# A diagonal loaded as 16 long rows and placed on its partitions by TensorE

### What is the reference?

```python
# x [5120, 64], adj [5120, 5120], diag_u [2048], diag_i [3072], float32
h = maximum(layernorm(x), 0)
u = par_u[0] * par_u[1] * (diag_u[:, None] * h[:2048] @ W_u) + h[:2048]
i = par_i[0] * par_i[1] * (diag_i[:, None] * h[2048:] @ W_i) + h[2048:]
e = concatenate([u, i])
g = adj @ (adj.T @ e)
out = x + layernorm(g) * ln_gamma + ln_beta + h
```

### What does the change do?

`diag` is no longer loaded in pieces of 16 and 24 floats for each of 128 partitions. The two vectors go to 16 partitions, 128 and 192 floats each, as the first two loads of ScalarE's queue. GpSimd makes eight 16x128 matrices of ones and zeros (`place`, in a part of `work` that panel 1 overwrites later). TensorE multiplies each by the matching columns and sums in PSUM, 16 matmuls in all, in place of one of two warm-up matmuls and ahead of its first transposes. ScalarE copies the result to `diag` ahead of its first Square. The loads of panel 1 wait for the placing.

```diff
+        diag_rows = sb("diag_rows", [P // 8, T, 8])
+        place = work[0:P // 8, 1, 0:2, :].rearrange("a t w -> a (t w)").rearrange("a (q p) -> a q p", q=8)
+        diag_part = diag_rows[:].rearrange("a t q -> a (t q)")
...
             for u in range(2 * QUADS):
                 load_first(u)
 
+            sp.wait_ge(diag_placed, 1)
             for p in range(1, PANELS):
...
         def _(pool):
+            nc.gpsimd.memset(place, 0.0).then_inc(place_step, 1)
             nc.gpsimd.memset(eps[:], EPS).then_inc(eps_ready, 1)
...
             pool.dma_start(par_row[0:1, 1, :], row_of(par_i)).then_inc(par_in, 16)
+            pool.wait_ge(place_step, 1)
+            nc.gpsimd.affine_select(out=place, in_=place, compare_op=ALU.not_equal, fill=1.0, base=0,
+                                    pattern=[[1, 8], [-1, P]], channel_multiplier=8).then_inc(place_step, 1)
             nc.gpsimd.memset(ones, 1.0).then_inc(ones_ready, 1)
...
             pool.wait_ge(par_ready, 1)
-            pool.wait_ge(diag_in, 2 * 16)
+            pool.wait_ge(diag_ready, 1)
...
         def _(act):
+            act.dma_start(diag_part[:, 0:8 * TU], diag_u.rearrange("(a n) -> a n", a=P // 8)).then_inc(diag_in, 16)
+            act.dma_start(diag_part[:, 8 * TU:8 * T], diag_i.rearrange("(a n) -> a n", a=P // 8)).then_inc(diag_in, 16)
             act.wait_ge(cleared, 1)
             act.dma_start(w_two[0:D, 0, 0:D], W_u).then_inc(w_u_in, 16)
-            act.dma_start(diag[:, 0:TU], diag_u.rearrange("(p t) -> p t", t=TU)).then_inc(diag_in, 16)
-            act.dma_start(diag[:, TU:T], diag_i.rearrange("(p t) -> p t", t=TI)).then_inc(diag_in, 16)
             act.dma_start(w_two[0:D, 1, 0:D], W_i).then_inc(w_i_in, 16)
...
+            act.wait_ge(diag_placed, 1)
+            nc.scalar.copy(diag[:], v_sum[0][:, 0:T]).then_inc(diag_ready, 1)
             square(0)
...
             pe.wait_ge(warm_ready, 1)
-            for _ in range(2):
-                nc.tensor.matmul(spare[0][:], warm[:, 0:P], warm, start=True, stop=True)
+            nc.tensor.matmul(spare[0][:], warm[:, 0:P], warm, start=True, stop=True)
+
+            pe.wait_ge(diag_in, 2 * 16)
+            pe.wait_ge(place_step, 2)
+            for first, tiles in ((0, TU), (TU, TI)):
+                for q in range(8):
+                    last = nc.tensor.matmul(v_sum[0][:, first:first + tiles], place[:, q],
+                                            diag_part[:, 8 * first + tiles * q:8 * first + tiles * q + tiles],
+                                            start=q == 0, stop=q == 7)
+            last.then_inc(diag_placed, 1)
             pe.wait_ge(ident_ready, 1)
...
             def add_quads(s, first, end):
+                if s == 0 and first == 0:
+                    pe.wait_ge(diag_ready, 1)
                 for q in range(first, end):
```

More of the change, by code:

```diff
@@ L129, in build @@
         diag_in = sem("diag_in")
+        place_step = sem("place_step")
+        diag_placed = sem("diag_placed")
+        diag_ready = sem("diag_ready")
         norm_in = sem("norm_in")
```

### What did one profiled run look like?

How to read it: one execution, slowest core, us unless ns; L and a number is a source line. 1 busy time by engine, 2 the same in 40 slices (tenths; PEclk the granted TensorE clock), 3 DMA queues, 4 the chain that set the end, 5 groups by cost and what they waited for, 6 DMA issues and landing times.

```text
span 380.2 us, 12554 instructions
## 1 busy us (share of the span) xinstructions
PE 369.2 (97%) x5802; PEld 222.6 (59%) x5802; DVE 284.1 (75%) x336; ACT 69.4 (18%) x177; POOL 54.9 (14%) x87
## 2 busy tenths in 40 slices
PE   8989999999999999999999999999999999999993
PEld 5644456676665466456645654674566456456982
DVE  6998979794699099639936990996399269849756
ACT  5620320500050005002300500050022005001121
POOL 6749400100010001001000100010010001001055
PEclk9999999999999999999999999999999999999998
DMA  8999999969795898789597958988795989920012
GB/s 243 351 344 351 386 386 387 383 215 386 278 387 173 320 359 307 270 276 390 187 388 281 388 181 308 366 296 278 280 391 176 393 279 386 382 102 2 5 45 97
DMA packets 60868, 108.40 MB, mean 285 GB/s; under 512 B 2544, under 2 KB 14064, under 8 KB 60816
## 3 DMA queue, kind: packets, MB, share of 16 engines
q1 hardware_dynamic: 59952, 107.22, 79.5%
q10 hardware_dynamic: 736, 0.32, 0.3%
q0 software_dynamic: 128, 0.07, 0.1%
HBM read 106.29 MB, written 1.31 MB: 283 GB/s over the span
## 4 chain that ended last, share of the span: by engine, by line
PE 87%; SPq 5%; DVE 4%; DMA 2%; issue 0%; ACT 0%; DVEq 0%
PE rest_sum L752 39%; PE h_sum L786 33%; PE rest_sum L805 7%; SPq L238 4%; DMA work<-adj_dram 2%; DVE work L533 2%; PE rest_sum L731 2%; PE rest_sum L839 2%; PE h_sum L839 2%; PE h_sum L805 1%; SPq L234 1%; PE rest_sum L850 0%; DVE xr L688 0%; DVE h_acc L569 0%; DVE fin L642 0%
## 5 line engine op out<-in xcount | busy, mean ns | idle before, releaser
L533 DVE STREAM_TRANSPOSE work<-work 128x1024 f32<-128x1024 f32 x200 | 227.4, 1205 | 69.3 <-PE rest_sum L752 67.7
L752 PE MATMUL rest_sum<-work,e 128*64 128x256 f32 x1440 | 157.6, 380 | 0.0
L752 PEld LDWEIGHTS rest_sum<-work,e 128*64 128x64 f32 x1440 | 102.6, 137 | 58.2 <-issue 7.7
L786 PE MATMUL h_sum<-work,v_rep 32*64 32x512 f32 x2304 | 127.0, 588 | 0.0
L786 PEld LDWEIGHTS h_sum<-work,v_rep 32*64 32x64 f32 x2304 | 54.6, 132 | 65.7 <-issue 59.7
L446 ACT COPY v_rep<-v_t 32x256 f32<-32x256 f32 x68 | 27.4, 403 | 215.6 <-DVE v_t L547 199.0
L341 POOL COPY v_rep<-v_t 32x256 f32<-32x256 f32 x36 | 14.4, 399 | 295.4 <-DVE v_t L547 266.2
L805 PE MATMUL rest_sum<-work,v_rep 32*64 32x256 f32 x896 | 26.0, 377 | 0.2 <-DVE work L533 0.2
L805 PEld LDWEIGHTS rest_sum<-work,v_rep 32*64 32x64 f32 x896 | 20.1, 131 | 5.6 <-DVE work L533 3.0
L731 PE MATMUL rest_sum<-work,e 128*64 128x256 f32 x160 | 19.0, 384 | 0.9 <-DMA work<-adj_dram 0.9
L731 PEld LDWEIGHTS rest_sum<-work,e 128*64 128x64 f32 x160 | 10.7, 136 | 8.0 <-DMA work<-adj_dram 2.0
(11 more groups left out here) (93 smaller groups left out, 149.6 us busy)
## 6 DMA issues: line engine op xcount, KB each, us to landing
work<-adj_dram SPq DMA_DIRECT2D x90, 1024.0 KB, 11.3
work<-adj_dram SPq DMA_DIRECT2D x20, 512.0 KB, 8.9
xr<-x_dram SPq DMA_DIRECT2D x5, 256.0 KB, 4.7
out_dram<-xr SPq DMA_DIRECT2D x8, 128.0 KB, 1.9
out_dram<-xr ACTq DMA_DIRECT2D x2, 128.0 KB, 1.8
gamma<-L_gnn_ln_gamma_dram POOLq DMA_DIRECT2D x1, 32.0 KB, 5.7
beta<-L_gnn_ln_beta_dram POOLq DMA_DIRECT2D x1, 32.0 KB, 5.8
w_two<-L_gnn_W_u_dram ACTq DMA_DIRECT2D x1, 16.0 KB, 3.6
```

What stands on the lines that cost most here:

```text
L533: nc.vector.transpose(pair, pair).then_inc(pair_turned, 1)
L752: last = nc.tensor.matmul(part[D * h:D * h + D], e[:, t, :], work[:, p % 2, t, W // 2 * h:W // 2 * h + W // 2], start=t in (0, 2 * split), ...
L786: last = nc.tensor.matmul(h_sum[g][D * h:D * h + D, 0:WIDE * SQ].rearrange("d (b t r) -> d b t r", b=2, r=SQ), block_of(p, g, j), wide_row ...
```

### What were the times without the change?

| | |
|---|---|
| median of 3 runs | 382.07 us (381.95 to 382.17) |
| profiled execution | 382.05 us, span 380.2 us |
| PE busy | 369.2 us, 97% of the span |
| DVE, ACT, POOL busy | 284.1, 69.4, 54.9 us |
| mean granted clock of TensorE | 0.997 |
| DMA | 108.40 MB, mean 285 GB/s |
| packets under 512 B | 2544 of 60868 |
| the chain that ended last, by engine | PE 87%, SPq 5%, DVE 4%, DMA 2% |

### Faster or slower?

Change in run time: +1.6%.

The kernel after takes 388.11 us (387.92 to 388.38, four runs) against 382.12 us for the kernel before on the same chip: ratio 1.0155, 95% interval 1.0135 to 1.0175, 6.0 us slower. The profiled spans are 386.4 and 380.2 us.

The account below looks back on a forecast made before the run. The start was taken as bound by the adjacency stream and, close behind, e's chain, with TensorE full afterwards. Square 4.2 us late, e about 3.4 us late, less 0.9 us slack: 2.5 us longer, 384.5 us, range 382.2 to 386.8.

Parts of the forecast that it names:

- the price of a pass: Placing on TensorE at the start: 0.12 us for each of 32 passes, 3.9 us in all, ending near 8.6 us.
- the forecast 9.0 us: First Square on ScalarE, after placing and copy: starts near 9.0 us instead of 4.82, 4.2 us late.
- The other way that the prediction named: Placing passes cost half, lighter queue brings adjacency earlier, e stays within the slack: 381.2 us; chance of faster 0.12.
- The lost warm-up: TensorE's start: one warm-up matmul goes; listed among the removed pieces, with no size given.
- take up 0.6 us: VectorE at the start: busy with other rows for about 0.6 us, which absorbs part of the Square's delay.
- win back 0.2 us: VectorE at the start: no longer held about 0.2 us by GpSimd's scaling waiting for diag.
- 0.8 us had been reckoned: Chain that makes e: Square 4.2 us late, e only about 3.4 us late, through VectorE's 0.6 and 0.2 us.
- the 0.9 us that were read from the transfers: TensorE's wait for the adjacency stream in line 731: slack of 0.9 us, taken off e's delay.
- 2.48 us forecast: Whole kernel: e about 3.4 us late, less 0.9 us of slack, given as 2.5 us longer.

### Why was the prediction wrong, though its side was right?

The prediction was 384.5 us, 2.4 us slower, for the reason that 16 placing matmuls stand ahead of the first transposes on TensorE and of the first Square on ScalarE. It measured 388.11 us, 6.0 us slower, above the stated range of 382.2 to 386.8 us.

**The main cause** is the one named: TensorE spends 6.90 us on placing before ScalarE may square the first rows. With 2 of the 16 placing matmuls and all else as changed the kernel took 383.21 us, so the length of the other 14 carries 4.9 of the 6.0 us. The first Square moved from 4.82 to 11.98 us, e was complete 7.04 us later, and later on TensorE is busy all the time (299.72 of 300 us between 60 and 360 us), so that nearly all of it stayed to the end.

**The step that failed is the price of a pass,** that is, of one of the two records that each fp32 matmul has in the trace (32 for the 16 placing matmuls). The prediction took 0.12 us for each of 32 passes, from the eight passes of the products in the kernel before, which took 0.97 us at 6.8 us; it so reckoned 3.9 us. Measured were 6.90 us, 0.216 us a pass. The row that gave the price was taken at TensorE's quick rate, and the change moved the work to a stretch in which it was slow, with one warm-up matmul less before it. The start was forecast well (matrix ready at an estimated 4.7 us, measured 3.63 + 1.09 = 4.72 us), so the Square came at 11.98 instead of the forecast 9.0 us: 3.0 us of the miss. The other way that the prediction named, passes at half its price, did not come either.

That it is the rate and not the shape is shown twice. With four warm-up matmuls ahead of it the same placing took 3.64 us, 0.114 us a pass, close to the forecast, and the kernel 386.46 us, though the placing began 2 us later. And the same 32 passes run once more at 31 us had weight loads of 187 ns, against 328 ns at the start. 6.90 to 3.64 us is a ratio of 1.9, near that of TensorE's two levels, 2.4 and 1.2 GHz. The Trainium skill, page "TensorE: Matmul & The Clock Gate", section "Part 1: The HAM clock gate", has it that "the default state is throttled, and activity releases the throttle". The trace agrees in so far as the warm-up's own weight loads turned from 0.34 to 0.19 us at 5.0 us in the kernel with four warm-ups. It does not agree in the kernel after, where TensorE was active in 6.94 of 7.00 us from 4.80 us on and its weight loads stayed slow, at a median of 328 ns; here the measurement decides. On the shape, the section "Step-by-step: what each phase is for" of the same page of the Trainium skill says that the time to load weights goes with the number of columns and not with that of rows; the traces agree, with 187 ns for 16 rows and 192 ns for the products' 128 rows at the quick rate, both with 128 columns.

**The lost warm-up was named and not priced.** Alone it costs nothing: the kernel before with one warm-up took 381.96 us. Together with the placing it can: with the second warm-up put back, two executions took 384.7 and 385.0 us and two 388.2 and 388.5 us. The traced one of 388.5 us had slow passes throughout; that those of 384.8 us had quick ones is inferred from the 3.5 us between them, near 6.90 - 3.64 = 3.26 us, and was not traced. Their mean granted clock, 0.987 and 0.993 against 0.998 and 0.999 in the longer two, fits that: in the kernel with four warm-ups, where the clock fell behind a quick placing, it was 0.991 to 0.995 too.

**What should have been absorbed came back.** The prediction let VectorE take up 0.6 us and win back 0.2 us that it had waited for diag. The first was right: its first sum of squares moved by 6.63 us (6.02 to 12.65 us) while the Square moved by 7.16 us. Then the products at the slow rate (weight loads 1.83 instead of 0.97 us) made it wait 0.75 us ahead of the first product, which came 7.34 us later than before (8.65 to 15.99 us). The 0.2 us weren't won back either, since GpSimd's scaling, freed from the wait for the diag load, waited for the parameters from ScalarE, which now stand behind the placing, until 14.28 us. In all e lost 7.04 us, only 0.12 us less than the Square, where 0.8 us had been reckoned.

**The slack behind it** was 7.04 - 6.40 = 0.64 us instead of the 0.9 us that were read from the transfers; VectorE's turning of the panel, which starts behind VectorE's own last product into e (at 26.09 us), ended last there and not TensorE's wait for the adjacency.

The terms add up: 2.48 us forecast, + 2.98 for the Square, + 0.68 not absorbed, + 0.26 of slack make 6.40 us, the delay of the first products with the turned panel; the spans differ by 6.2 us, and where the 0.2 us came back is not shown.

**What stays open** is why the rate did not rise during the placing, and fell behind the 32 passes in both kernels in which they were seen quick (to a granted clock of 0.50 with four warm-ups, of 0.51 behind the passes run once more at 31 us). The profile has TensorE busy all through the slow placing. The number of warm-ups ahead does not settle it: in the kernel before, two are followed by quick weight loads of the transposes (205 ns on average for the first four, 140 ns for the next four), while with the same two ahead of the placing the traced execution stayed slow. No run here varied the passes themselves.

### What carries over to other kernels?

A price read from a row holds for the state of the engine in that row: passes priced at 0.12 us from a row at 6.8 us took 0.216 us each at 4.8 us. Small matmuls ahead of an in-order chain delay every engine behind them: here the placing took 6.90 us for 20 KB, and 14 of its 16 matmuls cost 4.9 us at the end, to save a load whose wait had held VectorE for 0.2 us. Before a wait is replaced by work, look at how long it held the chain, not at how long it lasted.

### What did the hardware show beyond what was expected?

- The granted-clock column reads 1.00 in the start of the kernel after (4.80 to 11.80 us), while the weight loads there have their slow duration, 328 ns; after a quick stretch the column does follow, with 0.50 in the kernel with four warm-ups and 0.51 in the one that ran the 32 passes once more at 31 us. In these traces the rate at the start can be read from the weight loads only.

```profile
4.80:11.80 7.00, 6.94 (x33) 6.92 (x33) 1.75 (x3) 0.00 (x0) 1.79 (x9) 1.00 1.05 352
```

- TensorE stayed slow in the kernel after through some 12 us of busy time, from 4.83 us to about 17.2 us, where the products' weight loads turn from 333 to 192 ns. The two rows below are from 16 to 17.3 us and from 17.3 to 18.7 us, with the mean ns of one load behind the busy time. In the traced execution with the 32 passes run once more, whose start has the same program, the turn came about 2 us sooner, between 14.8 and 15.5 us.

```profile
L743 PEld LDWEIGHTS h_sum<-w_two,v_rep 128*128 128x128 f32 x5 | 1.1, 310 | 0.0
...
L743 PEld LDWEIGHTS h_sum<-w_two,v_rep 128*128 128x128 f32 x12 | 1.5, 194 | 0.0
```

- With the longer rows diag landed 2.3 and 2.6 us after its issue (medians of the transfers' view) instead of 4.4 and 4.9 us, and was issued about 1 us earlier; how much of this is due to the rows and how much to the earlier issue was not separated. None of it reached the end.
